# Two-layer cross attention: the first layer's context product on column parts of 64, 32 and 32

## The chip, the cores and the metric

One core of a Trainium2 chip runs the whole program. The metric is the device time of one execution in microseconds, the median of several runs. Beside it stands one execution taken by the hardware profiler, whose trace gives every time below.

## The reference

`x` is (8, 256, 128): eight batches of 256 tokens with 128 features. `ctx` is (8, 512, 64): 512 context rows of 64 features for each batch. Two cross attentions follow one another.

```
# layer 0: softmax over the TOKENS (axis 1), then residual and layer norm
q = x @ Wq + bq;  k = ctx @ Wk + bk;  v = ctx @ Wv + bv
w = softmax((q @ k.T) / sqrt(128), axis=tokens)      # 256 x 512 for a batch
x = layernorm(w @ v + x) * gamma + beta
# layer 1: softmax over the context rows, then output projection and residual
Q = x @ Wq + bq;  K = ctx @ Wk + bk;  V = ctx @ Wv + bv
x = x + softmax(Q @ K.T / sqrt(128)) @ V @ Wo + bo
```

Because `v = ctx @ Wv + bv`, the kernel first multiplies the weights by the raw context and only then by `Wv`. In layer 0 this needs, for each token, the 64 sums of weight times context and one sum of the weights alone, which multiplies `bv`.

## The kernel before

A batch passes through some twenty steps on five engines. The order of each engine's queue is written out by hand: each engine has one loop over iterations `i`, in which every step stands with a batch offset (`if_batch(step, i - 3)`). So several batches are in work at a time, and an instruction that waits holds back what stands behind it on its engine. Semaphores connect the engines.

Layer 0 of a batch `b`: TensorE makes scores `S0`, context rows on partitions and 256 tokens in the free dimension, in four chunks of 128 context rows, two halves of two chunks (`mm_s0`, L408 to L411). VectorE takes the maximum over tokens (`max0`, L744), ScalarE the exponential and its sum (`exp0`, L612 and L614), VectorE inverts the sums (L751), and GpSimd multiplies the context rows by the inverse (`divide_ctx`, L270) into `ctxz`. A chunk of `ctxz` is 128 context rows by 65 columns: 64 features and a column of ones (times the inverse).

Then comes the step that is changed. `mm_rT` (L508) multiplies, for each of the four chunks, `ctxz` (65 columns, the stationary operand) by the exponentials `w0` (256 tokens), all four adding up in one PSUM tile `RT` of 65 x 256 in bank 4. In float32 each product is two passes in the trace, so a batch has eight. VectorE copies `RT` to SBUF (`copy_rT`, L834), TensorE multiplies the copy by the 65 rows of `Wv` and `bv` (`mm_y`, L520), and VectorE adds `x` (`add_x`, L771). Variance and normalization follow on VectorE, GpSimd and ScalarE (`norm`, L819 and L647).

Layer 1 follows in the same manner: transposes of the normalized rows (L423, copied at L662), projection (L430, its rounding L624), scores (`mm_s1`, L442 and L443), maximum (L777), exponential (L632), transposes of the weights into banks 4 and 5 (`mm_w1T`, L456; copied by ScalarE at L639 and VectorE at L790), and the context product `mm_r1T` (L474). L474 has only 64 columns per chunk, since it needs no sums. It puts even chunks on columns 0 to 63 of TensorE's array and odd ones on columns 64 to 127, and the next product's weights, which stand there twice, add both halves.

Bank 4 has two users: `RT` of layer 0 and the first half of the layer-1 transposes. So `mm_w1T(b, 0)` waits for `rT_ready` of batch `b + 4` (L448), and from batch 5 on `mm_rT` waits for the copy of the transposes (L502).

In TensorE's queue an iteration `i` ends with `mm_g1(i - 4)`, `mm_r1T(i - 6)`, both halves of `mm_rT(i - 1)`, `mm_w1T(i - 5, 1)`; the next one begins with the first half of the scores, the projection L381 and `mm_w1T(i - 6, 0)`. So for batches 5 to 7 the changed product follows directly on L474, while for batches 0 to 4 there is no L474 yet. On VectorE `copy_rT(i - 3)` stands ahead of `norm`, of the next `max0` and of the copies. On ScalarE an iteration ends with the exponentials of the second half (and in the first iterations a cast, L652), and begins with `norm`, `round_g0` (L604), `copy_r1T` (L668), `copy_w1T`, `copy_ynT` and the exponentials of the first half.

Of the kernel before, what the change touches and what calls it, by code (L numbers as in the profile page):

```python
# [26 lines left out]
ALU = mybir.AluOpType  # L27
ACT = mybir.ActivationFunctionType
AX = mybir.AxisListType

P = 128
B, T, E = 8, 256, 128
M, L = 512, 64
LA = L + 1
NT = T // P
NM = M // P
# [5 lines left out]
R = QB_LOW + 1  # L42
# [20 lines left out]
def build(nc, xT, xr, ctxT, ctx, packA, packB, wv0, rows, out):  # L63
    es = ExitStack()
    with es:
        def sb(name, shape, dt=F32):
            return es.enter_context(nc.sbuf_tensor(name, shape, dt))

        def ps(name, shape, dt=F32):
            return es.enter_context(nc.psum_tensor(name, shape, dt))  # L70

        def sem(name):
            return es.enter_context(nc.semaphore(name))
# [7 lines left out]
        cT_h1 = sb("cT_h1", [R, B, M], F32R)  # L81
        pa = sb("pa", [P, A_COLS])
        pb = sb("pb", [P, B_COLS])
        wv0_sb = sb("wv0_sb", [LA, E])
        rows_sb = sb("rows_sb", [2, 2 * E])
        x_sb = sb("x_sb", [P, B, NT, E])

# [19 lines left out]
        w0 = sb("w0", [P, 2, NM, T])  # L107
# [1 line left out]
        nmax0 = sb("nmax0", [P, 2, NM])  # L109
        rz0 = sb("rz0", [P, 2, NM])  # L110
        ctxz = sb("ctxz", [P, 2, NM, LA])
        rT = sb("rT", [LA, 2, T])
        stats = sb("stats", [P, 2, NT, 6])
        mv = sb("mv", [P, 2, NT, 2])
        var_eps = sb("var_eps", [P, 2, NT])
# [21 lines left out]
        bank7 = ps("bank7", [P, M])  # L137
        bank4, bank5 = (WT[:, n].rearrange("p c t -> p (c t)") for n in range(NT))
# [1 line left out]

        G0, G1 = bank7[0:R, 0:T], bank6[0:R, 0:T]
        G0_1 = bank6[0:R, 0:T]
        RT, R1T = bank4[0:LA, 0:T], bank7[:, 0:T]
        Y = bank5[:, 0:T].rearrange("p (n e) -> p n e", n=NT)
        YNT = bank6[:, 0:T]
        OUT = bank7[:, 0:T].rearrange("p (n e) -> p n e", n=NT)
# [35 lines left out]
        def two(name):  # L182
            return [sem(f"{name}_{h}") for h in range(2)]
# [6 lines left out]
        g0_mm, g0_h, g0_l, g0_ready = sem("g0_mm"), sem("g0_h"), sem("g0_l"), sem("g0_ready")  # L190
        s0_mm, nmax0_ready, w0_ready = two("s0_mm"), two("nmax0_ready"), two("w0_ready")
        rz0_ready, ctxz_ready = two("rz0_ready"), two("ctxz_ready")
        rT_mm, rT_ready, y_mm = two("rT_mm"), sem("rT_ready"), sem("y_mm")
        stats_ready, mv_ready, vareps_ready = sem("stats_ready"), sem("mv_ready"), sem("vareps_ready")
        yx_ready, rstd_ready, yn_ready = sem("yx_ready"), sem("rstd_ready"), two("yn_ready")
        nmean_ready, shift_ready = sem("nmean_ready"), sem("shift_ready")
# [139 lines left out]
        def _(pe):  # L336
            t = nc.tensor
# [162 lines left out]
            def mm_rT(b, h):  # L500
                if h == 0 and b >= 5:
                    pe.wait_ge(w1T_ready[0], b - 4)  # L502
                if h == 0 and b >= 1:
                    pe.wait_ge(rT_ready, b)
                pe.wait_ge(ctxz_ready[h], b + 1)
                pe.wait_ge(w0_ready[h], b + 1)
                for c in range(2 * h, 2 * h + 2):
                    last = t.matmul(RT, ctxz[:, b % 2, c], w0[:, b % 2, c], start=(c == 0), stop=(c == NM - 1))  # L508
                last.then_inc(rT_mm[h], 1)

            def mm_y(b):
                pe.wait_ge(rT_ready, b + 1)
                if b == 0:
                    pe.wait_ge(small_in, 32)
                if b >= 4:
                    pe.wait_ge(w1T_ready[1], b - 3)
                if b >= 1:
                    pe.wait_ge(yx_ready, b)
                for n in range(NT):
                    last = t.matmul(Y[:, n], rT[:, b % 2, n * P:(n + 1) * P], wv0_sb[:, :], start=True, stop=True)  # L520
                last.then_inc(y_mm, 1)

            def mm_out(b):
# [20 lines left out]
            for i in range(-1, B + 5):  # L544
                if_batch(mm_s0, i, 0)
                if i not in (0, 1):
                    if_batch(mm_g0, i + 1)
                if i == -1:
                    mm_g0(1)
                if_batch(mm_w1T, i - 6, 0)  # L550
                if_batch(mm_s1, i - 5, 1)
                if_batch(mm_ynT, i - 4)
                if_batch(mm_out, i - 7)
                if_batch(mm_s1, i - 5, 0)
                if i == 2:
                    prepare_products()
                if i == 3:
                    prepare_rows()
                if_batch(mm_y, i - 2)
                if_batch(mm_s0, i, 1)  # L560
                if i == 0:
                    mm_g0(2)
                if_batch(mm_g1, i - 4)
                if_batch(mm_r1T, i - 6)
                if_batch(mm_rT, i - 1, 0)
                if_batch(mm_rT, i - 1, 1)
                if_batch(mm_w1T, i - 5, 1)
                if i == 3:
                    prepare_bias()
# [8 lines left out]
        def _(act):  # L578
            a = nc.scalar
# [7 lines left out]
            def copy_weights():  # L587
                act.wait_ge(prep_mm, 4)
                a.activation(Wvo[:, :], pWvo, ACT.Copy).then_inc(prep_act, 1)
                a.activation(gamma_bc[:, :], pgamma, ACT.Copy).then_inc(prep_act, 1)  # L590
                a.activation(bias_bc[:, :], pbias, ACT.Copy).then_inc(prep_act, 1)
# [58 lines left out]
            def round_cT_hl(b):  # L650
                act.wait_ge(cT_in[load_of(b)], 16)
                a.activation(cT_hl[L:2 * L, b], ctxT_sb[0:L, b * M:(b + 1) * M], ACT.Copy).then_inc(cT_ra, 1)  # L652

            def repeat_g0(b):
                act.wait_ge(g0_l, b + 1 - FP)
                a.activation(g0_hh[L:2 * L, b % 2], g0_hh[0:L, b % 2].bitcast(F32), ACT.Copy).then_inc(g0_ready, 1)

            def copy_ynT(b):
                act.wait_ge(ynT_mm, b + 1)
                if b >= 2:  # L660
                    act.wait_ge(g1_mm, b - 1)
                a.activation(ynT[:, b % 2], YNT, ACT.Copy).then_inc(ynT_ready, 1)  # L662
# [13 lines left out]
            def if_batch(step, b, *half):  # L676
                if 0 <= b < B:
                    step(b, *half)

            for i in range(-3, B + 4):  # L680
                if_batch(norm, i - 2, 1)
                if i == 2:
                    copy_weights()
                if_batch(round_g0, i + 3)
                if_batch(copy_r1T, i - 5)
                if_batch(copy_w1T, i - 4)
                if_batch(copy_ynT, i - 2)
                if_batch(exp0, i + 2, 0)
                if_batch(exp1, i - 3, 1)
                if_batch(round_g1, i - 2)  # L690
                if_batch(exp1, i - 3, 0)
                if i + 3 >= FP:
                    if_batch(repeat_g0, i + 3)
                if_batch(exp0, i + 2, 1)
                if 2 <= i + 4 < EARLY:
                    round_cT_hl(i + 4)
# [6 lines left out]
        def _(dve):  # L703
            v = nc.vector
# [124 lines left out]

            def copy_rT(b):  # L830
                dve.wait_ge(rT_mm[1], b + 1)
                if b >= 2:
                    dve.wait_ge(y_mm, b - 1)
                v.tensor_copy(rT[:, b % 2], RT).then_inc(rT_ready, 1)  # L834

            def repeat_g1(b):
                dve.wait_ge(g1_l, b + 1)
# [7 lines left out]
            def if_batch(step, b, *half):  # L845
                if 0 <= b < B:
                    step(b, *half)

            for i in range(-1, B + 6):
                if_batch(variance, i - 4)  # L850
                if_batch(repeat_g1, i - 6)
                if i == 5:
                    scale_bias()
                if_batch(copy_rT, i - 3)
                if_batch(norm, i - 5, 0)
                if_batch(invert_z1, i - 7)
                if_batch(max0, i - 1, 0)
                if_batch(copy_w1T, i - 7)
                if_batch(invert_z0, i - 2, 1)
                if_batch(max1, i - 6, 1)  # L860
                if_batch(write_out, i - 8)
                if i >= FP:
                    if_batch(low_g0, i)
                if i == 3:
                    scale_weights()
                if_batch(max1, i - 6, 0)
                if_batch(max0, i - 1, 1)
                if_early(round_cT_h1, i + 1)
                if 0 <= i + 1 < 2:
                    round_cT_hl(i + 1)  # L870
                if_batch(add_x, i - 3)
                if_batch(invert_z0, i - 1, 0)
                if_batch(low_g1, i - 5)
# [52 lines left out]
```

## Time and profile before

| | |
|---|---|
| Runs shown | 78.9, 79.59, 83.08 us; median 79.59 |
| Profiled execution | 78.64 us, its span 76.8 us |
| TensorE's granted clock | 0.997 of full speed |
| Busy share of the span | TensorE 93%, VectorE 78%, ScalarE 72%, GpSimd 57% |

The span runs from the first to the last instruction; the 1.8 us beside it lie around them. A busy share is an average over the start with its loads, a middle in which all engines work on several batches, and an end in which only layer 1 is left. What a change is worth is read from the stage in which the changed step stands, and from the wait that ends last there. "PE" is TensorE's matmul row and "PEld" its weight loads, DVE is VectorE, ACT ScalarE, POOL GpSimd. A matmul's duration in the trace is longer than the distance to the next one, since matmuls are pipelined; distances between starts tell the throughput.

### The profile page before, as it was taken

What the parts mean: (1) busy time and instruction counts of PE and PEld (TensorE: products, weight loads), DVE (VectorE), ACT (ScalarE), POOL (GpSimd) and SP (SyncE); (2) the same over time, 40 slices, a digit from 0 to 9 for tenths busy, and PEclk for the clock granted to TensorE, in tenths of its full rate; (3) what the DMA queues carried; (4) which work ended last, traced back from release to release, by engine and by line L of the source; (5) the groups of instructions that cost most, each with busy time, mean ns of one, the idle gap of its engine ahead of it and who ended that gap; (6) DMA issues with size and microseconds to landing.
All of it is one profiled execution on the core that took longest, in us unless ns stands there. A gap on an engine that the chain in (4) does not pass through costs nothing.

```text
span 76.8 us, 1727 instructions
## 1 busy us (share of the span) xinstructions
PE 71.2 (93%) x440; PEld 52.2 (68%) x440; DVE 59.8 (78%) x178; ACT 55.3 (72%) x160; POOL 44.0 (57%) x84
## 2 busy tenths in 40 slices
PE   4999798999998999999999999999999999997970
PEld 3856475978867688787588756846857677673740
DVE  3759668798498999999949977875879988886430
ACT  0632999988499989999977893781678688857410
POOL 5978437457969889959962654727334750703000
PEclk9999999999999999999999999999999999999998
DMA  0799899999141040000000200020020020202022
GB/s 13 229 265 250 260 246 266 296 212 369 65 113 41 0 137 4 0 0 0 9 0 0 68 0 0 0 68 4 9 68 0 0 73 0 68 0 68 9 68 68
DMA packets 5803, 6.42 MB, mean 84 GB/s; under 512 B 607, under 2 KB 4386, under 8 KB 5794
## 3 DMA queue, kind: packets, MB, share of 16 engines
q1 hardware_dynamic: 5332, 5.56, 26.0%
q0 software_dynamic: 160, 0.52, 2.5%
q10 hardware_dynamic: 302, 0.23, 0.9%
q8 instruction: 4, 0.07, 0.3%
q14 instruction: 5, 0.04, 0.2%
HBM read 5.26 MB, written 1.05 MB: 82 GB/s over the span
## 4 chain that ended last, share of the span: by engine, by line
PE 71%; DVE 9%; ACT 6%; DMA 5%; issue 4%; SPq 2%; DVEq 0%; ACTq 0%
PE WT L508 14%; PE WT L456 8%; PE bank L474 7%; PE S L442 5%; PE S L443 5%; DMA ctxT_sb<-in_ctxT 5%; PE WT L520 5%; PE bank L430 5%; PE bank L532 4%; PE S L409 4%; PE S L410 3%; PE bank L423 3%; DVE cT_h L828 2%; PE bank L381 2%; DVE nmax L744 2%
## 5 line engine op out<-in xcount | busy, mean ns | idle before, releaser
L508 PE MATMUL WT<-w,ctxz 128*65 128x256 f32 x64 | 15.3, 381 | 0.0
L744 DVE TENSOR_REDUCE nmax<-S 128x2 f32<-128x512 f32 x16 | 10.9, 685 | 2.9 <-PE S L410 1.7
L632 ACT ACTIVATE w<-S,nmax 128x512 f32<-128x512 f32 x16 | 11.0, 688 | 1.6 <-DVE nmax L777 1.2
L508 PEld LDWEIGHTS WT<-w,ctxz 128*65 128x65 f32 x64 | 8.5, 137 | 5.3 <-issue 1.2
L270 POOL TENSOR_TENSOR ctxz<-ctx_sb,rz 128x130 f32<-128x130 f32 x16 | 6.4, 402 | 9.4 <-DVE rz L751 9.3
L777 DVE TENSOR_REDUCE nmax<-S 128x1 f32<-128x512 f32 x16 | 10.9, 680 | 1.0 <-PE S L443 1.0
L261 POOL TENSOR_TENSOR cT_hl<-ctxT_sb,cT_h 64x512 fp32r<-64x512 f32 x8 | 10.5, 1318 | 0.8 <-DVE cT_h L828 0.8
L299 POOL TENSOR_TENSOR x1b<-x1g,bias_bc 128x256 f32<-128x256 f32 x8 | 5.8, 726 | 8.3 <-DVE o_sb L800 8.0
L456 PE MATMUL WT<-ident,w 128*128 128x128 f32 x64 | 9.4, 277 | 0.2
L639 ACT ACTIVATE w1T<-WT 128x512 f32<-128x512 f32 x8 | 4.8, 596 | 6.6 <-PE WT L456 6.6
L612 ACT ACTIVATE w<-S,nmax 128x256 f32<-128x256 f32 x16 | 7.6, 472 | 2.7 <-DVE nmax L744 2.6
L456 PEld LDWEIGHTS WT<-ident,w 128*128 128x128 f32 x64 | 7.3, 140 | 2.9 <-issue 1.8
L442 PE MATMUL S<-cT_hl,g_hh 128*128 128x512 f32 x16 | 7.8, 488 | 0.1
L409 PE MATMUL S<-g_hh,cT_hl 128*128 128x256 f32 x24 | 7.5, 332 | 0.2 <-DVE cT_h L828 0.2
L614 ACT ACTIVATE w<-S,nmax 128x256 f32<-128x256 f32 x16 | 7.6, 472 | 0.0
L474 PE MATMUL bank<-w1T,ctx_sb 128*64 128x256 f32 x48 | 6.5, 391 | 0.2 <-issue 0.2
L443 PE MATMUL S<-cT_h,g_lq 97*128 97x512 f32 x16 | 6.4, 399 | 0.0
L410 PE MATMUL S<-g_lq,cT_h 97*128 97x256 f32 x24 | 6.3, 283 | 0.0
L283 POOL TENSOR_TENSOR rstd<-var_eps,halves 128x2 f32<-128x2 f32 x8 | 6.0, 750 | 0.0
L790 DVE COPY w1T<-WT 128x512 f32<-128x512 f32 x8 | 5.4, 677 | 0.7 <-PE WT L456 0.7
L295 POOL TENSOR_TENSOR x1g<-yn,gamma_bc 128x256 f32<-128x256 f32 x8 | 5.9, 735 | 0.0
L624 ACT ACTIVATE g_hh<-bank,bg_high,high_g 97x256 fp32r<-97x256 f32 x8 | 4.5, 568 | 1.4 <-PE bank L430 1.4
(104 smaller groups left out, 162.9 us busy)
## 6 DMA issues: line engine op xcount, KB each, us to landing
out<-o_sb SPq DMA_DIRECT2D x7, 128.0 KB, 1.8
ctx_sb<-in_ctx SPq DMA_DIRECT2D x4, 130.0 KB, 4.0
ctx_sb<-in_ctx SPq DMA_DIRECT2D x2, 260.0 KB, 6.9
xT_sb<-in_xT SPq DMA_DIRECT2D x4, 128.0 KB, 3.8
x_sb<-in_xr SPq DMA_DIRECT2D x4, 128.0 KB, 3.8
xT_sb<-in_xT SPq DMA_DIRECT2D x2, 256.0 KB, 5.4
ctxT_sb<-in_ctxT SPq DMA_DIRECT2D x2, 256.0 KB, 6.3
x_sb<-in_xr SPq DMA_DIRECT2D x2, 256.0 KB, 7.0
```

What stands on the lines that cost most here:

```text
L261: pool.tensor_tensor(cT_hl[0:L, b], ctxT_sb[0:L, b * M:(b + 1) * M], cT_h1[0:L, b].bitcast(F32), ALU.subtract).then_inc(cT_ready, 1)
L409: t.matmul(S0[:, c], cT_hl[:, b, c * P:(c + 1) * P], g0_hh[:, b % 2], start=True, stop=False)
L410: last = t.matmul(S0[:, c], cT_h1[:, b, c * P:(c + 1) * P], g0_lq[:, b % 2], start=False, stop=True)
L442: t.matmul(S1[:, n], g1_hh[:, b % 2, n * P:(n + 1) * P], cT_hl[:, b], start=True, stop=False)
L443: t.matmul(S1[:, n], g1_lq[:, b % 2, n * P:(n + 1) * P], cT_h1[:, b], start=False, stop=True).then_inc(s1_mm[n], 1)
L456: last = t.transpose(WT[:, n, c], w1[:, b % 2, n, c * P:(c + 1) * P], ident[:, :])
L474: last = t.matmul((R1T_5 if b == 5 else R1T)[half], ctx_sb[:, b, c, 0:L], w1T[:, b % 2, c], start=(c < 2), stop=(c >= 2))
L508: last = t.matmul(RT, ctxz[:, b % 2, c], w0[:, b % 2, c], start=(c == 0), stop=(c == NM - 1))
L612: a.activation(w0[:, b % 2, 2 * h], S0[:, 2 * h], ACT.Exp, bias=nmax0[:, b % 2, 2 * h:2 * h + 1], accum_out=z0[:, b % 2, 2 * h:2 * h + 1])
L632: a.activation(w1[:, b % 2, n], S1[:, n], ACT.Exp, bias=nmax1[:, b % 2, n:n + 1], accum_out=z1[:, b % 2, n:n + 1]).then_inc(w1_ready[n], 1)
L744: v.tensor_reduce(nmax0[:, b % 2, 2 * h:2 * h + 2], S0[:, 2 * h:2 * h + 2], AX.X, ALU.max, negate=True).then_inc(nmax0_ready[h], 1)
L777: v.tensor_reduce(nmax1[:, b % 2, n:n + 1], S1[:, n], AX.X, ALU.max, negate=True).then_inc(nmax1_ready[n], 1)
```

## The change

The product of a batch is split by columns of the array. The 64 feature columns of chunks 0, 1 and 2 go to the left half (columns 0 to 63) and add up there; those of chunk 3 go to the right half. The column of weight sums is a product of its own: the one column is repeated 32 times by a broadcast, and the sums of chunks 0 and 2 go to columns 64 to 95, those of chunks 1 and 3 to columns 96 to 127, into the first 256 columns of bank 4 (`SUM`), while the features go into the second 256. The order in the queue is: features 0, sum 0, sum 1, features 1, sum 2, sum 3, features 2, features 3.

The copy becomes two steps. A new step `move_rT` on ScalarE, at the head of its iteration, copies the right half of bank 4 (64 partitions x 512: the sums and the features of chunk 3) to SBUF. VectorE waits for it and then adds the left half in PSUM to the moved features. `mm_y` multiplies 97 rows instead of 65: 64 features, two rows that hold the sums of two chunks each, against `bv` twice, and rows of zeros between them. `rT` and `wv0_sb` grow to 128 partitions, and the load of `wv0` with them.

```diff
-        RT, R1T = bank4[0:LA, 0:T], bank7[:, 0:T]
+        SUM, RT, R1T = bank4[:, 0:T], bank4[:, T:2 * T], bank7[:, 0:T]
...
-                for c in range(2 * h, 2 * h + 2):
-                    last = t.matmul(RT, ctxz[:, b % 2, c], w0[:, b % 2, c], start=(c == 0), stop=(c == NM - 1))
+
+                def product(c, place, start, stop):
+                    return t.matmul(place, ctxz[:, b % 2, c, 0:L], w0[:, b % 2, c], start=start, stop=stop)
+
+                def row_sum(c):
+                    quarter = slice(L + 32 * (c % 2), L + 32 * (c % 2 + 1))
+                    t.matmul(SUM[quarter], ctxz[:, b % 2, c, L:LA].to_broadcast([P, 32]), w0[:, b % 2, c], start=(c < 2), stop=(c >= 2))
+
+                if h == 0:
+                    product(0, RT[0:L], True, False)
+                    row_sum(0)
+                    row_sum(1)
+                    last = product(1, RT[0:L], False, False)
+                else:
+                    row_sum(2)
+                    row_sum(3)
+                    product(2, RT[0:L], False, True)
+                    last = product(3, RT[L:2 * L], True, True)
                 last.then_inc(rT_mm[h], 1)
...
-                    last = t.matmul(Y[:, n], rT[:, b % 2, n * P:(n + 1) * P], wv0_sb[:, :], start=True, stop=True)
+                    last = t.matmul(Y[:, n], rT[0:R, b % 2, 0, n * P:(n + 1) * P], wv0_sb[0:R], start=True, stop=True)
...
+            def move_rT(b):
+
+                act.wait_ge(rT_mm[1], b + 1)
+                if b >= 2:
+                    act.wait_ge(y_mm, b - 1)
+                a.activation(rT[L:2 * L, b % 2].rearrange("p a t -> p (a t)"), bank4[L:2 * L], ACT.Copy).then_inc(rT_moved, 1)
...
             for i in range(-3, B + 4):
+                if_batch(move_rT, i)
                 if_batch(norm, i - 2, 1)
...
             def copy_rT(b):
                 dve.wait_ge(rT_mm[1], b + 1)
+                dve.wait_ge(rT_moved, b + 1)
                 if b >= 2:
                     dve.wait_ge(y_mm, b - 1)
-                v.tensor_copy(rT[:, b % 2], RT).then_inc(rT_ready, 1)
+                v.tensor_tensor(rT[0:L, b % 2, 0], RT[0:L], rT[L:2 * L, b % 2, 1], ALU.add).then_inc(rT_ready, 1)
...
-        "wv0": np.concatenate([np.asarray(L0_xattn_Wv), row(L0_xattn_bv)], 0),
+        "wv0": np.concatenate([np.asarray(L0_xattn_Wv), row(L0_xattn_bv), np.zeros((31, E), np.float32), row(L0_xattn_bv),
+                               np.zeros((31, E), np.float32)], 0),
```

## Rows read from the trace of the kernel before

**Rows 1.** The page: busy us, share of the span, instructions of each engine.
```profile
PE 71.2 (93%) x440; PEld 52.2 (68%) x440; DVE 59.8 (78%) x178; ACT 55.3 (72%) x160; POOL 44.0 (57%) x84
```

**Rows 2.** The page: chain that ended last, shares by engine, then by line.
```profile
PE 71%; DVE 9%; ACT 6%; DMA 5%; issue 4%; SPq 2%; DVEq 0%; ACTq 0%
PE WT L508 14%; PE WT L456 8%; PE bank L474 7%; PE S L442 5%; PE S L443 5%; DMA ctxT_sb<-in_ctxT 5%; PE WT L520 5%; PE bank L430 5%; PE bank L532 4%; PE S L409 4%; PE S L410 3%; PE bank L423 3%; DVE cT_h L828 2%; PE bank L381 2%; DVE nmax L744 2%
```

**Rows 3.** Stages: window us, busy PE, PEld, DVE, ACT, POOL, clock, DMA share, GB/s.
```profile
22.00:27.00 5.00, 4.68 (x30) 3.55 (x30) 4.53 (x19) 4.91 (x16) 4.17 (x10) 1.00 0.24 59
27.00:32.10 5.10, 5.10 (x32) 4.03 (x31) 5.07 (x16) 4.71 (x16) 4.74 (x9) 1.00 0.16 50
32.10:39.20 7.10, 7.10 (x48) 5.24 (x46) 6.24 (x20) 6.98 (x23) 5.83 (x13) 1.00 0.01 2
39.20:46.40 7.20, 7.20 (x50) 5.46 (x49) 6.15 (x19) 5.93 (x19) 3.63 (x9) 1.00 0.06 18
```

**Rows 4.** Chain in order of time, batch 3: start us, us, what.
```profile
25.16 1.73 PE WT L508 x8
```

**Rows 5.** TensorE timeline around L474 (narrow windows): start us, us, what, count.
```profile
35.99 0.38 PE L430 MATMUL bank<-ynT,W 128*97 128x256 f32 x1
36.30 0.44 PE L474 MATMUL bank<-w1T,ctx_sb 128*64 128x256 f32 x2
...
36.99 0.39 PE L474 MATMUL bank<-w1T,ctx_sb 128*64 128x256 f32 x2
37.31 0.43 PE L508 MATMUL WT<-w,ctxz 128*65 128x256 f32 x1
```

**Rows 6.** Chain in order of time, products of unlike shape.
```profile
17.99 0.22 PE S L363 x2
18.21 0.41 PE S L364 x2
```

**Rows 7.** Chain in order of time, after the product of batch 6.
```profile
46.48 0.44 PE WT L456 x4
46.92 0.12 issue
47.04 0.63 PE WT L456 x4
```

**Rows 8.** Timeline of TensorE and VectorE after the product of batch 6.
```profile
46.32 0.60 PE L456 MATMUL WT<-ident,w 128*128 128x128 f32 x4
...
46.52 0.42 DVE L834 COPY rT<-WT 65x256 f32<-65x256 f32 x1 [0.87 <-PE WT L508]
```

**Rows 9.** Groups by form, 12 to 57 us: busy us, mean ns, idle before.
```profile
L771 DVE TENSOR_TENSOR y<-WT,x_sb 128x256 f32<-128x256 f32 x8 | 3.3, 412 | 0.0
L639 ACT ACTIVATE w1T<-WT 128x512 f32<-128x512 f32 x4 | 2.4, 594 | 4.3 <-PE WT L456 4.3
```

**Rows 10.** Chain in order of time: a pass of the scores, a projection.
```profile
32.98 0.43 PE bank L381 x2
...
39.69 0.12 PE S L409
```

**Rows 11.** Timelines of batches 0 and 4 around the place of the move.
```profile
13.35 0.63 ACT L652 ACTIVATE cT_hl<-ctxT_sb 64x512 fp32r<-64x512 f32 x1
14.01 0.56 ACT L604 ACTIVATE g_hh<-bank,bg_high,high_g 97x256 fp32r<-97x256 f32 x1
...
13.58 0.69 DVE L744 TENSOR_REDUCE nmax<-S 128x2 f32<-128x512 f32 x1 [0.44 <-PE S L410]
...
14.23 0.52 PE L520 MATMUL WT<-wv_sb,rT 65*128 65x128 f32 x3
...
33.00 0.49 ACT L647 ACTIVATE yn<-y,shift,rstd 128x128 f32<-128x128 f32 x1
...
33.25 0.27 PE L456 MATMUL WT<-ident,w 128*128 128x128 f32 x1
```

**Rows 12.** The page: GB/s that the DMA engines moved, in 40 slices.
```profile
GB/s 13 229 265 250 260 246 266 296 212 369 65 113 41 0 137 4 0 0 0 9 0 0 68 0 0 0 68 4 9 68 0 0 73 0 68 0 68 9 68 68
```

More of the change, by code:

```diff
@@ L83, in build @@
         pb = sb("pb", [P, B_COLS])
-        wv0_sb = sb("wv0_sb", [LA, E])
+        wv0_sb = sb("wv0_sb", [P, E])
         rows_sb = sb("rows_sb", [2, 2 * E])
@@ L111, in build @@
         ctxz = sb("ctxz", [P, 2, NM, LA])
-        rT = sb("rT", [LA, 2, T])
+        rT = sb("rT", [P, 2, 2, T])
         stats = sb("stats", [P, 2, NT, 6])
@@ L192, in build @@
         rz0_ready, ctxz_ready = two("rz0_ready"), two("ctxz_ready")
-        rT_mm, rT_ready, y_mm = two("rT_mm"), sem("rT_ready"), sem("y_mm")
+        rT_mm, rT_moved, rT_ready, y_mm = two("rT_mm"), sem("rT_moved"), sem("rT_ready"), sem("y_mm")
         stats_ready, mv_ready, vareps_ready = sem("stats_ready"), sem("mv_ready"), sem("vareps_ready")
```

## The prediction

> **What bounds the kernel now.** I read the page first, then the chain of waits, then busy time by stages, then single engines around the product that is changed. The page has TensorE busy for 93% of the span [rows 1], but a pipelined TensorE always looks busy, so the chain decides: 71% of it is TensorE work, and the largest single entry, 14%, is the product that the change rewrites, L508 [rows 2]. The stages add a warning. Between 22 and 39.2 us ScalarE is busy for 4.91 of 5.00, 4.71 of 5.10 and 6.98 of 7.10 us, and VectorE for 5.07 of 5.10 in the middle one [rows 3]. There all three engines are nearly full, and work that leaves TensorE for the two others isn't free.
>
> **The product itself.** One batch of L508 is eight passes in 1.73 us, 0.216 each [rows 4]. The model for column parts is L474, whose two 64-wide halves run beside each other: of its eight passes two begin at 36.30 and the last two at 36.99 [rows 5]. Those 0.69 us are three steps of 0.216 and the 0.05 of the next sentences, so a pair costs one step. But the change of width is paid at both ends. The last full-width pass begins at 35.99 and the first half-width one at 36.30, 0.31 later instead of 0.216; that first pass then lasts 0.44 (two together) against 0.38 to 0.39 of an ordinary one, as its weights were not loaded ahead. On the way back the last half-width pass begins at 36.99 and L508 at 37.31, with 0.43 for its first [rows 5]. I take 0.09 + 0.05 = 0.14 us for each change of width. Another change of shape, from all rows of the array to one row, costs more: L363 takes 0.22 us and the equally long L364 0.41 [rows 6], 0.19 more.
>
> **The change, part by part.**
>
> (1) Steps. In the written order a batch is now: chunk 0 (64 wide); the sums 0 and 1 (32 wide, beside each other); chunk 1 (64); sums 2 and 3 (32); chunks 2 and 3 (64, beside each other). No row shows a 64-wide part next to a 32-wide one, so its cost lies between two ends. At the one end unlike widths run beside each other as the two halves do: the left half carries three chunks, six steps, 1.30 us. At the other every change of width is paid as in rows 5: five groups of two steps, 10 x 0.216 = 2.16 us, plus the changes. I take the second, because every change of width or shape in the trace that rows 5 and 6 show costs a gap, and only parts of equal width are seen beside each other. That is 2 steps, 0.43 us, more than now, 8 x 0.43 = 3.45 us. The Trainium skill, TensorEngine Tiling (Array Packing), Key Properties, says that going from one tiling mode to another drains the engine while going from tile to tile of one mode does not, and lists 64 and 32 columns as different modes. The rows at 128 and 64 agree with it; by it the sum is this one.
>
> (2) Changes of width. Batches 0 to 4 stand between full-width products: none now, six then. Batches 5 to 7 follow L474 directly, which pays two already: six instead of two, four more. 5 x 6 + 3 x 4 = 42 changes x 0.142 = 5.97 us. With the gap alone (0.09) it is 3.8, with the 0.20 of rows 6 it is 8.4; these are the ends for the range.
>
> (3) The way from the product to its reader. Now VectorE copies the result; L834 starts at 46.52 and takes 0.42. The last pass of L508 began one step before 46.32, at 46.10, so 0.42 passes until the copy starts [rows 8]. Then TensorE's next transposes into the same bank (L456, first half) start at 47.04, having waited: the chain shows 0.12 of issue time ahead of them, and 0.63 where four cost 0.44 [rows 7]. With the change ScalarE moves 64 x 512 first. The nearest row is its copy of 128 x 512 from the same bank, 594 ns; the add is nearest to the VectorE addition L771, 412 ns [rows 9]. So from the last pass: 0.42 + 0.05 + 0.59 + 0.05 + 0.41 + 0.10 = 1.6 us (the last is the handover to TensorE from 46.94 to 47.04, which holds a weight load; for the two others I estimate half of it), where it is 0.94 now. In batches 6 and 7 TensorE has only the other four transposes (0.44) to do meanwhile. It is ready 0.65 after the last pass, 0.80 with the change back to full width that is counted above: a stall of 0.80, less the 0.29 that 0.94 - 0.65 leaves now, 0.51 each. Batch 5 has four score passes more, 0.12 each [rows 10], hence 1.27 of cover and 0.33 of stall. Sum 1.35 us. In batch 4 a projection of 0.43 [rows 10] makes the cover 1.7: no stall. ScalarE, VectorE: behind the new wait on ScalarE stand the normalization, the copies and the next exponentials; behind VectorE's, the next normalization and maximum. With TensorE as slow as (1) and (2) make it, they catch up within the batch, and I cost their queues at nothing; if that cover is gone, the price is that of the first rival.
>
> (4) Small edits. The next product has 97 rows of weights instead of 65: its 128 columns set its time, nothing. The weight rows grow from 32.5 KB to 64, issued at the start while loads bind: between nothing and 0.12 us (31.5 KB at the 229 to 265 GB/s of the page's second to fourth slices [rows 12], say 260); I take 0.12, as the chain waits for loads there. Semaphores and the doubled instructions: nothing, the pairs of rows 5 begin within 0.01 us.
>
> Sum: 3.45 + 5.97 + 1.35 + 0.12 = 10.9 us on the profiled execution's 78.64, 89.5 us. That execution stands 0.95 under the median of the runs shown (79.59) and 0.26 under their lowest; I leave the forecast at **89.5**. Its own range is 87.4 (gap alone) to 92.0 (0.20 a change).
>
> **Rivals.**
>
> *The parts do run beside each other, and the new hand-over sets the pace: 81.9 us, slower.* TensorE then saves 0.43 in batches 5 to 7 and 0.43 - 0.28 = 0.15 in batches 0 to 4, 2.0 us in all, but gives it back and more. In batch 0 ScalarE is in an exponential and then a cast (L652) and reaches the move where L604 starts now, 14.01; with 0.59 + 0.05 + 0.41 the add ends at 15.06, and the product L520, which starts at 14.23 now, waits until 15.16: 0.93 [rows 11]. In batch 4 the move goes where the normalization L647 starts now, 33.00; the add ends at 34.05, and the transposes of 33.25 start at 34.15: 0.90 [rows 11]. In batches 2 and 3 ScalarE, full [rows 3], is 0.59 later each. Batches 5 to 7 lose 0.07 each (0.65 more of way, against a last pass 0.43 + 0.14 earlier). 0.93 + 0.90 + 1.18 + 0.2 = 3.2. For it: the pairs of rows 5, and the full engines. Against it: no row with unlike widths side by side. The Trainium skill speaks for it in the same section, where tiles are said to load and multiply independently; rows 5 bear that out for equal widths only.
>
> *They run beside each other and the hand-over is covered: 76.6 us, faster.* 78.64 - 2.0. It is decided by ScalarE: if the move begins as soon as the product lands, in batches 0 and 4 above all, TensorE sets the pace. The 1.27 idle us of ScalarE from 39.2 to 46.4 [rows 3] speak for it, the stages before that against it.
>
> *Beside each other, with about half of the hand-over lost: 78.6 to 80.2.* The loops give back in idle VectorE time, as the 0.44 us ahead of its maximum L744 in batch 0 [rows 11], what the first rival adds up.
>
> That the change doesn't do what it says is the forecast itself: the right quarters don't work while the left half does.
>
> **How the numbers follow.** Forecast 0.57, first rival 0.26, covered 0.07, half 0.10. A measurement of this kernel tells about 2% from no change, 1.6 us. Slower is the forecast and the first rival, 0.83; within 2% the third, 0.10; faster the second, 0.07. The range reaches from just under the first rival, 80.6, to the forecast's upper end, 92; it leaves out the last two, 0.17.
>
> **What would show it.** Right: in the changed profile the first passes of the chunk and of the sums begin 0.5 us apart or more, never in the same step; a batch of the product takes 2.9 us from its first pass to the next product; 42 more gaps of 0.09 before passes of another width; the transposes after batches 6 and 7 wait 1.6 us from the last pass. Wrong: a sum's pass that begins within 0.01 us of a chunk's, a batch in 1.3 to 1.6 us, and then ScalarE without idle time from 12 to 40 us (first rival), or a move that starts right at the product's end everywhere (second). A move much shorter than 0.59 us would shrink (3), and a change of width that costs less between 64 and 32 than between 128 and 64 would shrink (2).

## The result, and the profile after

The changed kernel takes 89.85 us (median of four runs, 89.67 to 89.95), the kernel before 79.54 beside it: a ratio of 1.1325, 95% interval 1.1255 to 1.1395. That is slower by 10.3 us, where 10.9 on the profiled execution, 89.5 us, had been forecast. The profiled execution of after took 89.67 us, 11.0 more than that of before (78.64); its span is 87.9 us (76.8 before), its granted clock 1.0. Ratios and intervals leave out runs in a slower state, as the 83.08 us among the four of before, while medians keep them, so that 89.85 / 79.54 is a little under 1.1325.

The page of after: busy time of each engine (share of the span, instructions); the chain's shares by engine and by line; and the groups of the new steps (busy us, mean ns of one | idle us before them, and what ended it).
```profile
PE 81.3 (92%) x504; PEld 50.5 (57%) x504; DVE 60.4 (69%) x178; ACT 61.4 (70%) x168; POOL 43.4 (49%) x84
...
PE 86%; issue 4%; ACT 4%; DVE 3%; DVEq 0%; ACTq 0%
PE WT L509 15%; PE WT L513 10%; PE WT L456 8%; PE bank L474 6%; PE S L442 5%; PE WT L536 4%; PE S L443 4%; PE bank L430 4%; PE bank L381 4%; PE S L409 4%; PE S L342 4%; PE bank L548 3%; PE S L394 3%; PE S L410 3%; PE bank L423 3%
...
L509 PE MATMUL WT<-w,ctxz 128*64 128x256 f32 x64 | 15.4, 402 | 0.0
...
L859 DVE TENSOR_TENSOR rT<-WT,rT 64x256 f32<-64x256 f32 x8 | 3.3, 417 | 12.8 <-PE WT L509 9.8
...
L513 PE MATMUL WT<-w,ctxz 128*32 128x256 f32 x64 | 10.0, 391 | 0.0
...
L679 ACT ACTIVATE rT<-WT 64x512 f32<-64x512 f32 x8 | 4.7, 592 | 6.8 <-PE WT L509 6.7
```
L509 now holds the chunks, L513 the sums, L679 is the move on ScalarE and L859 the add on VectorE. TensorE's part of the chain rose from 71% [rows 2] to 86%, and the two lines of the product have 25% where L508 had 14%. VectorE has 60.4 us of work, about as much as before [rows 1], and ScalarE 6 us more, but both wait for TensorE: L679 for 6.7 us, L859 for 9.8.

The product of batch 0 in TensorE's timeline (start us, us, line, shapes, count):
```profile
10.89 0.38 PE L394 MATMUL S<-g_f,ctxT_sb 65*128 65x256 f32 x1
11.20 0.65 PE L509 MATMUL WT<-w,ctxz 128*64 128x256 f32 x2
11.77 0.63 PE L513 MATMUL WT<-w,ctxz 128*32 128x256 f32 x4
12.33 0.65 PE L509 MATMUL WT<-w,ctxz 128*64 128x256 f32 x2
12.90 0.62 PE L513 MATMUL WT<-w,ctxz 128*32 128x256 f32 x4
13.46 0.65 PE L509 MATMUL WT<-w,ctxz 128*64 128x256 f32 x4
14.04 0.39 PE L409 MATMUL S<-g_hh,cT_hl 128*128 128x256 f32 x1
```
There are five groups, one after the other, each 0.56 to 0.58 us after the one before it. Each group is two steps of 0.216, 0.43, so a change between 64 and 32 columns costs 0.13 to 0.14 us. Two sums do run beside each other (four passes of L513 take as long as two of L509), and so do chunks 2 and 3. But no pass of a sum begins beside one of a chunk, although they stand on other columns of the array and write to another part of the bank.

The chain after the product of batch 6 (start us, us, what):
```profile
54.84 0.58 PE WT L509 x4
55.42 0.59 PE WT L456 x4
56.01 0.66 issue
56.67 0.63 PE WT L456 x4
```
And the timeline of ScalarE and VectorE in the same stretch:
```profile
55.47 0.59 ACT L679 ACTIVATE rT<-WT 64x512 f32<-64x512 f32 x1 [1.57 <-PE WT L509]
...
56.15 0.42 DVE L859 TENSOR_TENSOR rT<-WT,rT 64x256 f32<-64x256 f32 x1 [2.39 <-PE WT L509]
```
The move starts as soon as the product has landed, the add 0.09 after the move's end, and the transposes that need the bank 0.10 after the add's end; TensorE stands for 0.66 us, where it stood for 0.12 [rows 7].

By batch, the first pass of the product in both traces, and by how much the way from it to the next batch's (for batch 7 to the end of the span) has grown:

| batch | before | after | growth | forecast |
|---|---|---|---|---|
| 0 | 10.70 | 11.20 | 1.00 | 1.28 |
| 1 | 15.18 | 16.68 | 1.30 | 1.28 |
| 2 | 20.04 | 22.84 | 1.26 | 1.28 |
| 3 | 25.00 | 29.06 | 1.54 | 1.28 |
| 4 | 30.17 | 35.77 | 1.10 | 1.28 |
| 5 | 37.31 | 44.01 | 1.32 | 1.33 |
| 6 | 44.54 | 52.56 | 1.50 | 1.51 |
| 7 | 51.11 | 60.63 | 1.59 | 1.51 |

The forecast column is 0.43 of steps and six changes of 0.142 for batches 0 to 4, and for batches 5 to 7 0.43, four changes and the stall that the prediction gave them. The growths are 10.6 us together. The spans differ by 11.1; the 0.5 that is left is that batch 0 started later.

### The profile page after: what moved, and what is told of

It reads as the page before. It is cut to its first block, busy times and chain, and to the rows that moved or that the text cites. A ratio compares the mean times of both kernels' runs of the same rounds, so it can differ in the third digit from the quotient of the medians.

```text
span 87.9 us, 1871 instructions
## 1 busy us (share of the span) xinstructions
PE 81.3 (92%) x504; PEld 50.5 (57%) x504; DVE 60.4 (69%) x178; ACT 61.4 (70%) x168; POOL 43.4 (49%) x84
## 4 chain that ended last, share of the span: by engine, by line
PE 86%; issue 4%; ACT 4%; DVE 3%; DVEq 0%; ACTq 0%
PE WT L509 15%; PE WT L513 10%; PE WT L456 8%; PE bank L474 6%; PE S L442 5%; PE WT L536 4%; PE S L443 4%; PE bank L430 4%; PE bank L381 4%; PE S L409 4%; PE S L342 4%; PE bank L548 3%; PE S L394 3%; PE S L410 3%; PE bank L423 3%
## 5 line engine op out<-in xcount | busy, mean ns | idle before, releaser
L509 PE MATMUL WT<-w,ctxz 128*64 128x256 f32 x64 | 15.4, 402 | 0.0
L768 DVE TENSOR_REDUCE nmax<-S 128x2 f32<-128x512 f32 x16 | 10.9, 683 | 2.5 <-PE S L394 1.3
L859 DVE TENSOR_TENSOR rT<-WT,rT 64x256 f32<-64x256 f32 x8 | 3.3, 417 | 12.8 <-PE WT L509 9.8
L801 DVE TENSOR_REDUCE nmax<-S 128x1 f32<-128x512 f32 x16 | 10.9, 682 | 0.8 <-PE S L443 0.6
L513 PE MATMUL WT<-w,ctxz 128*32 128x256 f32 x64 | 10.0, 391 | 0.0
L456 PEld LDWEIGHTS WT<-ident,w 128*128 128x128 f32 x64 | 6.8, 140 | 5.4 <-issue 5.0
L509 PEld LDWEIGHTS WT<-w,ctxz 128*64 128x64 f32 x64 | 4.9, 135 | 8.4 <-issue 7.6
L679 ACT ACTIVATE rT<-WT 64x512 f32<-64x512 f32 x8 | 4.7, 592 | 6.8 <-PE WT L509 6.7
L474 PE MATMUL bank<-w1T,ctx_sb 128*64 128x256 f32 x48 | 6.5, 391 | 0.2 <-issue 0.2
```

What stands on the lines that cost most here:

```text
L456: last = t.transpose(WT[:, n, c], w1[:, b % 2, n, c * P:(c + 1) * P], ident[:, :])
L474: last = t.matmul((R1T_5 if b == 5 else R1T)[half], ctx_sb[:, b, c, 0:L], w1T[:, b % 2, c], start=(c < 2), stop=(c >= 2))
L509: return t.matmul(place, ctxz[:, b % 2, c, 0:L], w0[:, b % 2, c], start=start, stop=stop)
L513: t.matmul(SUM[quarter], ctxz[:, b % 2, c, L:LA].to_broadcast([P, 32]), w0[:, b % 2, c], start=(c < 2), stop=(c >= 2))
L768: v.tensor_reduce(nmax0[:, b % 2, 2 * h:2 * h + 2], S0[:, 2 * h:2 * h + 2], AX.X, ALU.max, negate=True).then_inc(nmax0_ready[h], 1)
L801: v.tensor_reduce(nmax1[:, b % 2, n:n + 1], S1[:, n], AX.X, ALU.max, negate=True).then_inc(nmax1_ready[n], 1)
```

## Experiments

The kernels are the changed one or the one before with one or two edits; the last is a version of its own. Times are medians, ratios are to the kernel before run on the same chip (78.84 us for the first four, 79.07 for the next four, 79.19 for the last). After itself was timed beside a before of 79.54, so a difference of its median to another run's is uncertain by some tenths of a microsecond. "From the first product on" means the time from batch 0's first pass of the product to the end of the span, in the traces; it leaves the start out.

**All parts 64 wide.** The sums fill all 64 right columns, so that every part is 64 wide. The steps stay ten (the right half has four sums and a chunk), only the 32 changes between 64 and 32 go.
```diff
-                    quarter = slice(L + 32 * (c % 2), L + 32 * (c % 2 + 1))
-                    t.matmul(SUM[quarter], ctxz[:, b % 2, c, L:LA].to_broadcast([P, 32]), w0[:, b % 2, c], start=(c < 2), stop=(c >= 2))
+                    t.matmul(SUM[L:2 * L], ctxz[:, b % 2, c, L:LA].to_broadcast([P, L]), w0[:, b % 2, c], start=(c == 0), stop=(c == NM - 1))
```


> The changed kernel with the sums on all 64 columns of the right half instead of on quarters of 32: every part of the product is 64 wide. The right half then does five products, the left half three, in the same written order; the rest is as in the changed kernel. Theory (a change of width stops everything, parts of equal width run beside each other): still ten steps of 0.216 a batch, but 32 of the 42 changes of width are gone, 32 x 0.142 = 4.5 us: 85.3 us, and a sum's first pass begins within 0.01 us of a chunk's. Rival (the sums do not run beside a chunk because of the written order, of the broadcast column or of the shared bank, and width has no part in it): the parts still follow one another, sixteen steps at worst, 89.9 us or more.

Measured: 86.59 us, ratio 1.0956 (1.0902 to 1.1009), 3.3 us less than after. TensorE's timeline in batch 0 (L512 are the sums here):
```profile
10.92 0.43 PE L509 MATMUL WT<-w,ctxz 128*64 128x256 f32 x1
10.93 0.43 PE L512 MATMUL WT<-w,ctxz 128*64 128x256 f32 x1
11.19 0.38 PE L509 MATMUL WT<-w,ctxz 128*64 128x256 f32 x1
11.19 0.38 PE L512 MATMUL WT<-w,ctxz 128*64 128x256 f32 x1
```
Chunk and sum begin within 0.01 us of each other once they have one width. The product is 2.00 us from its first to its last pass, where after has 2.54: 0.54 for four changes, 0.135 each, 4.3 us in eight batches. The expectation, 85.3, missed by a size, as only 3.3 came out at the end (3.25 from the first product on). The other 1.0 is missing in two places: from batch 0 to 1 and from batch 4 to 5 this kernel takes 5.49 and 8.15 us, hardly less than after (5.48 and 8.24), while every other batch is 0.43 to 0.56 shorter. The timeline of batch 4, whose last pass begins at 35.97:
```profile
36.84 0.59 ACT L678 ACTIVATE rT<-WT 64x512 f32<-64x512 f32 x1
37.24 0.60 PE L381 MATMUL bank<-xT_sb,W 128*97 128x256 f32 x2
37.52 0.42 DVE L858 TENSOR_TENSOR rT<-WT,rT 64x256 f32<-64x256 f32 x1 [1.26 <-issue]
38.09 0.63 PE L456 MATMUL WT<-ident,w 128*128 128x128 f32 x4 [0.25 <-DVE rT L858]
```
The move (L678) starts 0.87 us after the last pass, where after's starts 0.43 behind it. TensorE has other products until 37.84, then stands for 0.25 us until the add (L858) has ended; after's TensorE never stands in that batch.

**Fewer changes of width.** Chunk 1 goes ahead of the sums, so that the groups are 64, 32, 64: two changes a batch less, in the same ten steps.
```diff
                     product(0, RT[0:L], True, False)
+                    product(1, RT[0:L], False, False)
                     row_sum(0)
-                    row_sum(1)
-                    last = product(1, RT[0:L], False, False)
+                    last = row_sum(1)
```


> The changed kernel with one instruction moved: in the first half the features of chunk 1 stand ahead of the sums 0 and 1, so that the widths come in the order 64, 32, 64 instead of 64, 32, 64, 32, 64. Theory (price of 0.142 us for each change of width): two changes fewer a batch, 16 x 0.142 = 2.3 us, 87.6 us; the steps stay ten. Rival (each sum costs by itself, wherever it stands): no change, 89.9 us.

Measured: 87.96 us, 1.1133 (1.1077 to 1.1190). The product's passes span 2.27 us, 0.27 less than after's: again 0.135 a change. So the price hangs on the number of changes and not on the sums or the chunks themselves. Of the 2.2 us of sixteen changes 1.9 came out at the end, and 87.6 had been expected: as in the run above, batch 0 gives back nothing (5.49 us to batch 1) and batch 4 only 0.08.

**The hand-over alone.** The kernel before, with its product and its copy; ScalarE first copies 65 x 512 from the bank to a place that nothing reads, and VectorE's copy waits for that.
```diff
+                a.activation(rT_aside[:, b % 2], RT[:, None, :].to_broadcast([LA, 2, T]), ACT.Copy).then_inc(rT_moved, 1)
...
                 dve.wait_ge(rT_mm[1], b + 1)
+                dve.wait_ge(rT_moved, b + 1)
```


> The kernel before with the longer hand-over alone: the product stays eight full-width passes; ScalarE first copies it aside as 65 x 512 (each column twice) at the place of the move, and VectorE's copy waits for that. Theory (the first rival's reckoning: with TensorE at its old speed the hand-over is no longer covered): 0.93 + 0.90 + 1.18 us in batches 0 to 4 and 3 x 0.65 in batches 5 to 7, 5.0 us together: 84.5 us. Rival (ScalarE and VectorE catch up within the batch, and only the 1.35 us of stalls, or 1.95 without the changes of width, are paid): 80.9 to 81.5 us.

Measured: 84.50 us, 1.0700 (1.0613 to 1.0787): 5.7 us for the hand-over where TensorE keeps its pace (5.3 from the first product on; 5.0 had been reckoned). The chain's shares by engine:
```profile
PE 55%; ACT 22%; issue 13%; DVE 6%; DVEq 0%; ACTq 0%
```
ScalarE has 22% of it (4% in after), and 13% is issue time. Its longest pieces are 1.11 us ahead of VectorE's copy in batch 4, for which TensorE stands 0.82 us, and 0.80 each in batches 6 and 7, where TensorE waits for the bank. In batches 0 to 4 the aside copy starts 1.78, 1.22, 1.23, 0.64 and 1.31 us after the last pass begins; after's move starts 0.43 us behind it in every batch but the first (0.66).

**The product alone.** After's product, and instead of move and add one copy by VectorE, of 97 x 256. The sums and chunk 3 are left out of the result; the other steps and their order stay.
```diff
-                if_batch(move_rT, i)
...
-                dve.wait_ge(rT_moved, b + 1)
...
-                v.tensor_tensor(rT[0:L, b % 2, 0], RT[0:L], rT[L:2 * L, b % 2, 1], ALU.add).then_inc(rT_ready, 1)
+                v.tensor_copy(rT[0:R, b % 2, 0], RT[0:R]).then_inc(rT_ready, 1)
```


> The changed kernel's product on column parts, but no move on ScalarE and no add: VectorE makes one copy of 97 x 256 as before, so that the sums and chunk 3 are left out of the result. Theory (the product is what costs, the hand-over only the 1.35 us of the stalls in batches 5 to 7): 88.4 us, and the transposes after batches 6 and 7 start 0.94 us after the last pass. Rival (the hand-over through ScalarE and VectorE sets the pace also where TensorE is slow): clearly less, 86 us or below.

Measured: 87.84 us, 1.1112 (1.1049 to 1.1174), 9.0 us over before and 2.0 under after; 88.4, 1.45 under after, had been expected. From the first product on it is 8.45 over before and 2.17 under after. The chain after the product of batch 6:
```profile
54.28 1.20 PE WT L456 x8
```
All eight transposes take 1.20 us, where after takes 1.88 with its 0.66 of issue time. In batch 5 they take 0.59 and 0.44 here, so that 0.17 of waiting is left in batches 6 and 7.

**Every part 32 wide.** The 64 features become two parts of 32, so that four parts of one width stand beside each other: six steps a batch. Move and add stay as in after (the calls of `product`, cut here, pass the place as a column number). This makes the case of the first rival.
```diff
-                    return t.matmul(place, ctxz[:, b % 2, c, 0:L], w0[:, b % 2, c], start=start, stop=stop)
+                    for f in range(2):
+                        last = t.matmul(RT[place + 32 * f:place + 32 * f + 32], ctxz[:, b % 2, c, 32 * f:32 * f + 32], w0[:, b % 2, c], start=start, stop=stop)
+                    return last
```


> The changed kernel with every 64-wide part made as two parts of 32: features 0 to 31 and 32 to 63 of a chunk on two quarters, the sums on quarters as before, the same order, the same places in bank 4, the same hand-over through ScalarE and VectorE. Theory (only a change of width stops the parts): a chunk's passes and a sum's begin within 0.01 us of each other, six steps, 1.3 us a batch and no change inside it; that makes TensorE's work 0.16 us shorter than before in batches 0 to 4 and 0.29 in batches 5 to 7, 1.7 in all, but the hand-over alone cost 5.7 us, and of that only the 0.9 of the late batches is won back: 83.6 us. Rival (three or four parts do not run beside each other even at one width): 24 passes with ten steps or more, 87 us or above.

Measured: 84.37 us, 1.0692 (1.0626 to 1.0759), where 83.6 had been expected. The product now spans 1.12 us from its first pass to its last, and the kernel is still slower than before by 5.3 us (4.7 from the first product on). The page's chain shares by engine:
```profile
PE 53%; ACT 25%; issue 13%; DVE 6%; DVEq 0%; ACTq 0%
```
The chain in order of time, from batch 0's second exponentials on:
```profile
13.76 0.46 ACT w L632 x2
14.22 0.03 issue
14.24 0.63 ACT cT_hl L670
14.87 0.02 issue
14.89 0.60 ACT rT L681
...
15.59 0.06 DVE rT L861
15.65 0.28 issue
15.93 0.68 DVE nmax L770
16.61 0.02 issue
16.64 0.47 ACT w L630
```
That is a loop over two engines: exponentials, the cast, the move (L681), the add (L861), VectorE's maximum that stands behind it in its queue, and the next exponentials, which need that maximum. The same turn follows once more from 19.16 on, and TensorE isn't in either. The move starts 2.02, 1.51, 1.51, 1.06 and 1.74 us after the last pass in batches 0 to 4.

**The six-step product alone.** The same product, with the one copy by VectorE in place of move and add; the sums and chunk 3 are again left out of the result.

> All parts 32 wide as in the run of that name, and VectorE's single copy of 97 x 256 in place of move and add, so that the sums and chunk 3 are left out of the result: what the split alone could give if its result cost nothing more to read. Theory: the 1.7 us of TensorE's work, ratio to the kernel before 0.978, 77.2 us. Rival (in the middle VectorE and ScalarE are full and set the pace anyway): only the late batches gain, 0.9 us or less, ratio 0.99 to 1.00.

Measured: 77.88 us, 0.9848 (0.9799 to 0.9897), between the two expectations. TensorE's timeline of one product (L510 chunks, L515 sums):
```profile
15.86 0.41 PE L510 MATMUL WT<-w,ctxz 128*32 128x256 f32 x2
15.88 0.41 PE L515 MATMUL WT<-w,ctxz 128*32 128x256 f32 x2
16.10 0.39 PE L510 MATMUL WT<-w,ctxz 128*32 128x256 f32 x2
16.12 0.39 PE L515 MATMUL WT<-w,ctxz 128*32 128x256 f32 x2
```
Four parts run in each step. Beside the run above, the hand-over costs 84.37 - 77.88 = 6.5 us (6.1 from the first product on). And all that this product gains in eight batches, if its result costs no more to read, is 1.2 us. From the first product on it is 1.44, of which 1.15 come from batches 5 to 7.

**VectorE does both steps.** The six-step product, with VectorE copying the right half and then adding; ScalarE has no part in it.
```diff
-                if_batch(move_rT, i)
...
+                v.tensor_copy(rT[L:2 * L, b % 2].rearrange("p a t -> p (a t)"), bank4[L:2 * L]).then_inc(rT_moved, 1)
                 dve.wait_ge(rT_moved, b + 1)
```


> All parts 32 wide, the whole result, but VectorE does both halves of the hand-over, a copy of 64 x 512 (0.68 us by its copy of 128 x 512) and the add; ScalarE has no part in it. Theory (what costs is the place in ScalarE's queue more than the length of the way): the early waits behind ScalarE go, the 0.68 stays on VectorE: about 1.7 us over the kernel before, 80.5 us. Rival (the length of the way sets it, on whichever engine): as with ScalarE, 83.6 us.

Measured: 83.61 us, 1.0582 (1.0526 to 1.0638), the rival's number. My theory, that the move's place in ScalarE's queue is what costs, fell for the sum: only 0.8 us came back (1.26 from the first product on). The page's chain shares, and the group of the copy:
```profile
PE 64%; DVE 18%; issue 8%; ACT 6%; DVEq 0%; ACTq 0%
...
L859 DVE COPY rT<-WT 64x512 f32<-64x512 f32 x8 | 5.6, 694 | 1.3 <-PE WT L510 1.2
```
ScalarE fell from 25% of the chain to 6%, VectorE rose from 6% to 18%. The copy lasts 694 ns on VectorE. So in the sum it is the added work that costs, on whichever of the two engines. By batches the place counts too: batch 0, which loses 1.00 us with ScalarE's move, loses nothing here (4.50 us to batch 1, as without a hand-over), batch 4 loses 0.48 less, and batch 2 loses 0.30 more.

**The larger load alone.** The kernel before with `wv0` padded to 128 rows, of which 65 are used.

> The kernel before with the larger load of the weight rows alone (128 rows, 64 KB, in place of 65; the product reads the first 65). Theory: between nothing and 0.12 us. Rival (the load at the start delays the first scores by more, as the first product began 0.5 us later in the changed kernel's trace): 0.4 to 0.5 us.

Measured: 79.21 us, 1.0007 (0.9973 to 1.0042). Nothing that can be measured; the interval reaches to 0.3 us, so it doesn't tell 0.12 from nothing.

**A version that keeps what is good.** Only batches 5 to 7, which had most of the six-step product's gain, are split, all parts 32 wide. There ScalarE moves the right half while VectorE copies the left; both free the bank, and the add, now of two tiles in SBUF, stands behind the normalization.
```diff
+        SPLIT = 5
...
+                elif n == 0:
+                    pe.wait_ge(rT_moved, min(b + 4, B - 1) - SPLIT + 1)
+                    pe.wait_ge(rT_copied, min(b + 4, B - 1) - SPLIT + 1)
...
+                if b < SPLIT:
+                    v.tensor_copy(rT[0:LA, b % 2, 0], SUM[0:LA]).then_inc(rT_ready, 1)
+                else:
+                    v.tensor_copy(rT_left[:, b % 2], RT[0:L]).then_inc(rT_copied, 1)
...
+            def add_rT(b):
+                if b < SPLIT:
+                    return
+                dve.wait_ge(rT_moved, b - SPLIT + 1)
+                dve.wait_ge(rT_copied, b - SPLIT + 1)
+                v.tensor_tensor(rT[0:L, b % 2, 0], rT_left[:, b % 2], rT[L:2 * L, b % 2, 1], ALU.add).then_inc(rT_ready, 1)
```


> Batches 0 to 4 are done as before (four chunks of 65 columns, eight passes, one copy by VectorE). In batches 5 to 7 alone every part is 32 wide, so that the product is six steps: the trace of the kernel with all parts 32 wide has 1.12 us from its first pass to its last, against 1.51 to 1.56 before, so 0.4 us less in each of three batches. ScalarE moves the right half (64x512, 0.59 us in the changed kernel) while VectorE copies the left half; the bank comes free after the later of the two and the add of two tiles in SBUF comes behind VectorE's norm step. Theory: in batches 5 to 7 the transposes that follow wait for the bank alone, not for the add, which now costs at most 0.2 us more than the 0.94 us of the one copy; each late batch gains 0.2 to 0.3 us, 0.7 us in all, and the time is 0.99 of the time before (78.4 us if before is 79.1). Rival: the hand-over to two engines eats the gain in the late batches too, as it did in all the kernels that kept it (1.2 us a batch and more): ratio 1.00 to 1.02.

Measured: 78.58 us, 0.9910 (0.9879 to 0.9942): as expected: 0.9% under before, with the interval clear of 1, and well under after. Its profiled execution took 79.73, 1.2 over its median, and began its first product 1.8 us late; it is read by distances alone. From one batch's first pass to the next, batches 5 and 6 take 7.10 and 6.31 us (7.23 and 6.57 before), and from batch 7's to the end of the span 25.41 (25.65): 0.12, 0.26 and 0.24 less. The timeline after the product of batch 6, with the transposes that wait for the bank:
```profile
47.78 0.59 ACT L694 ACTIVATE rT<-WT 64x512 f32<-64x512 f32 x1 [0.33 <-PE WT L521]
47.78 0.42 DVE L876 COPY rT_left<-WT 64x256 f32<-64x256 f32 x1 [0.41 <-PE WT L521]
...
48.47 0.63 PE L461 MATMUL WT<-ident,w 128*128 128x128 f32 x4 [0.17 <-ACT rT L694]
48.48 0.42 DVE L883 TENSOR_TENSOR rT<-rT_left,rT 64x256 f32<-64x256 f32 x1
```
The transposes start 0.10 after the move's end, and the add no longer stands between. That is 1.14 us after the last pass begins, still later than before's 0.94; the gain comes from the product, which spans 1.12 us here and 1.56 before.

## Why the prediction held, and where its reckoning did not

The mechanism of the forecast is what the traces show: parts of unlike width one after the other, a price at each change, and a longer way to the reader in batches 5 to 7. Its total is met more closely than its parts, as told below the terms.

**(1) Steps.** Chosen between six and ten: ten it is, in five groups; the term was 3.45 us, with [rows 5] as the model. The run with the sums 64 wide has the same ten steps without the changes between 64 and 32, and the one with every part 32 wide has six; so it is unequal width that keeps the parts apart, not the split and not the order. By the rule that the prediction took from the Trainium skill, TensorEngine Tiling (Array Packing), Key Properties (a change of mode drains the engine, a change of tile doesn't), it should be so, and the timelines agree: 0.13 to 0.14 us at each of the four borders of 64 and 32 in a batch, 0.01 us between tiles of one width.

**(2) Changes of width.** Taken at 0.142, between 0.09 and 0.20. Measured between 64 and 32: 0.135, from the product's length in two runs. With 32 such changes and ten to and from full width at 0.142 the term is 5.74 us, where it was 5.97. The condition named under "what would show it", a cheaper change between 64 and 32 than between 128 and 64, holds by 0.007 us, which is nothing.

**(3) The way to the reader.** In batches 5 to 7 the transposes start 1.62 or 1.63 us after the last pass, 0.10 behind the add's end, where 1.6 was summed from [rows 8, 9]. The stretch from the product's end to the last of the eight transposes in batch 6 is 1.88 us in after, 1.19 in before's chain; less the 0.14 of the width change that (2) counts, 0.55 is the term, in batch 7 as well, taken at 0.51. Batch 5 shows 0.18 us of issue time and four transposes of 0.63 instead of 0.44, 0.37 against the 0.33 taken. Together 1.47 us where 1.35 was summed. The run with one copy bears it out from the other side: against after its distances from one batch's first pass to the next are 0.37, 0.68 and 0.65 us shorter in batches 5 to 7, 1.7 of the 2.17 that it saves. (In that run the waits of batches 6 and 7, which before has already, take up 0.14 each of the last width change; hence 1.7 and not 1.47.)

The queues of ScalarE and VectorE were costed at nothing, with TensorE's slowness as the cover. That holds in the main, as the move starts 0.43 us after the last pass in seven batches and 0.66 in the first. It does not hold in batches 0 and 3, where after is 0.15 and 0.23 us longer than the run with one copy. The timelines of after there, first batch 0, then batch 3:
```profile
15.09 0.42 DVE L859 TENSOR_TENSOR rT<-WT,rT 64x256 f32<-64x256 f32 x1 [1.87 <-ACT rT L679]
15.56 0.71 PE L536 MATMUL WT<-wv_sb,rT 97*128 97x128 f32 x4
...
33.16 0.35 DVE L843 TENSOR_SCALAR yn<-y,mv,rstd 128x128 f32<-128x128 f32 x1
33.56 0.44 PE L423 MATMUL bank<-ident,yn 128*128 128x128 f32 x2
```
In both TensorE goes on 0.05 us after VectorE ends: in batch 0 after the add itself, in batch 3 after the normalization that stands behind the add in VectorE's queue. So in batch 0 the hand-over already sets the pace of after: with ScalarE's move, products that span 1.18, 1.51, 2.00, 2.27 and 2.54 us all take 5.48 to 5.50 us from batch 0 to 1. Elsewhere the cover is what holds: the hand-over cost 2.0 us behind a product whose batch is some 1.1 us longer, a like one 5.7 behind the old product, and 6.5 behind one of six steps.

**(4) Small edits.** The load was taken at 0.12 and shows nothing beyond 0.3; whether it is 0.12 or nothing stays open.

Sum with the measured sizes: 3.45 + 5.74 + 1.47 = 10.7 us on the profiled 78.64, 89.3; its counterpart is 89.67. The 0.4 between them is about the 0.5 us by which batch 0's product began later in after's trace. In the traces of the experiments it begins anywhere between 10.83 and 12.51, so one trace doesn't tell whether that is the change.

That 10.7 stands so near the measured growth of 10.6 is in part luck. The run with one copy divides the growth: 8.45 us belong to the product and 2.17 to the hand-over. In that division, with the 0.14 of batches 6 and 7 on the side of the hand-over, the forecast has 9.42 - 0.28 = 9.14 and 1.35 + 0.28 = 1.63. The product cost 0.7 less, above all in batches 0 and 4 (0.85 and 1.07 instead of 1.28), and the hand-over 0.5 more, most of it in batches 0 and 3. Why the longer product isn't paid in full in batches 0 and 4 was not pursued.

**Where the reckoning was wrong** is in the rivals, which the chip could be made to run. For the first, parts beside each other and the hand-over setting the pace, 81.9 was worked out; the kernel that does it takes 84.4, ratio 1.069 instead of 1.04. Its step that failed is the adding up of single delays: in batches 0 and 1 the chain goes round the loop of exponentials, cast, move, add and maximum, which at TensorE's better pace has no slack. In batches 0 to 4 the hand-over costs 1.00, 0.17, 0.92, 0.83 and 1.24 us (distances of the six-step kernels with and without hand-over); 0.93, 0.59, 0.59 and 0.90 had been given to batches 0, 2, 3 and 4. Batches 5 to 7 lose 0.25 to 0.35 against before, not 0.07. The second and third rival rested on a saving of 2.0 in TensorE; the product alone, without hand-over, saves 1.2. So "covered" (76.6) lies under what the six-step product reaches without any hand-over, 77.9, and "half" (80.2 at most) would have needed a hand-over of 2.3 us where 6.5 was measured. Of the three rivals with parts beside each other only the first is left. Two expectations of the runs erred in the same way: with all parts 64 wide 85.3 was expected and 86.59 measured, as the quicker TensorE lets the hand-over through in batches 0 and 4, and with both steps on VectorE 80.5 was expected and 83.61 measured, as VectorE's longer queue costs nearly as much in batches 2 to 4.

## What to carry to other kernels

Split a product over column parts of one width only: a part of another width takes a step of its own and pays some 0.135 us at each border, and a column of sums with parts of its own is then dearer than as a 65th column. Price a hand-over to a second engine at the pace that the feeding engine will have: behind a slow product it cost less than 0.5 us in batches 0 to 4 together, behind a quick one 4.1. Apply such a change only in the stage where the shorter work comes out as time, as the last run did: there that was batches 5 to 7.

## What the runs showed of the hardware

Parts of equal width overlap to four abreast: two halves of the features and two sums, each 32 wide, begin within 0.02 us of one another, and a batch of 24 passes takes 1.12 us from first to last, where five steps of 0.216 are 1.08. Disjoint columns and disjoint parts of a bank do not help parts of unlike width: at the 32 borders of 64 and 32 in after none overlaps. And a copy of the same 64 x 512 from the bank takes 592 ns on ScalarE and 694 on VectorE.
